# A recommender tower on one core: projection on row halves, one spread copy, a turned result row, and more unread products

### Which function is being tuned?

```python
x = layer_norm(dense_t @ Wd.T, gd, bd)
y = layer_norm(jnp.einsum('bnd,ed->bne', sparse_t, Ws), gs, bs)   # 26 rows -> E = 128
y = jnp.einsum('bne,pn->bep', y, Wsi)                              # 26 -> PROJ = 32
y = layer_norm(y, gsi, bsi)
T = jnp.concatenate([x[:, None, :], jnp.swapaxes(y, 1, 2)], axis=1)
Z = jnp.einsum('bnd,bmd->bnm', T, T)
out = layer_norm(Z[:, TRIL_I, TRIL_J] @ Wl.T, gl, bl)              # z, 384 columns kept
...
h = jnp.concatenate([z, r_dense_t], axis=1)
h = jnp.maximum(h @ W_top1 + b_top1, 0.0)
h = jnp.maximum(h @ W_top2 + b_top2, 0.0)
y = h @ W_top3
```

### What was edited?

The projection runs as products on halves of TensorE's 128 rows, with `tile_position` (0, 0) and (64, 0). For each half, a product with the bias (float32r operands, high and low parts in separate rows) starts the sum and a float32 product of 64 rows with the weights ends it. Both halves are issued together. ScalarE copies the spread rows once, 128 partitions wide. VectorE prepares the bias parts at the start, and one more memset is made on GpSimd. The result column of a tile is turned by VectorE in blocks of 32x32, and the store takes 4 rows of 32 values. `keep_clock` takes a list of widths and is called at five places of the last periods.

```diff
-            for h in range(HALVES):
-                b = slice((1 - h) * D, (2 - h) * D)
-                sp.dma_start(proj_w[b, h, :], bs_rows).then_inc(s_bs, 16)
+            sp.dma_start(bs_sb[:], bs_rep).then_inc(s_bs, 16)
...
-                sp.wait_ge(s_y, t + 1)
-                sp.dma_start(out[:, t * P:(t + 1) * P].rearrange("o p -> p o"), y[:, t:t + 1]).then_inc(s_out, 16)
+                sp.wait_ge(s_y_t, t + 1)
+                sp.dma_start(out[:, t * P:(t + 1) * P].rearrange("o (q b) -> (o q) b", b=32), y_t[::32, t, :])\
+                  .then_inc(s_out, 16)
...
-            def project(g, h):
-
-                if g == 0 and h == 0:
-                    pe.wait_ge(s_bs, 16 * HALVES)
-                    pe.wait_ge(s_shift, HALVES)
-                    pe.wait_ge(s_x_n, TILES)
-                n = HALVES * g + h
-                pe.wait_ge(s_spr, n + 1)
-                if g:
-                    pe.wait_ge(s_terms, n - 1)
-                pe.matmul(proj_ps[h][:], proj_w[:, h, :], spr[:, g % 2, h, :], start=True, stop=True)\
-                  .then_inc(s_proj, 1)
+            def project(g):
+
+                if g == 0:
+                    pe.wait_ge(s_bias_w, 1)
+                    pe.wait_ge(s_shift, 1)
+                    pe.wait_ge(s_x_n, TILES)
+                    pe.wait_ge(s_dt, TILES // 2)
+                for h in range(HALVES):
+                    a = slice(h * D, (h + 1) * D)
+                    if g:
+                        pe.wait_ge(s_terms, HALVES * (g - 1) + h + 1)
+                    pe.matmul(proj_ps[h][:], bias_w[a, :], bias_v[a, :], start=True, stop=False, tile_position=(h * D, 0))
+                pe.wait_ge(s_spr, g + 1)
+                for h in range(HALVES):
+                    a = slice(h * D, (h + 1) * D)
+                    pe.matmul(proj_ps[h][:], proj_w[a, :], spr[a, g % 2, :], start=False, stop=True,
+                              tile_position=(h * D, 0)).then_inc(s_proj, 1)
...
-            def keep_clock():
+            def keep_clock(columns):
 
                 pe.wait_ge(s_prod, BLOCKS_ALL)
-                for _ in range(CLOCK_PRODUCTS):
-                    pe.matmul(gram_ps[:], ident, wl[:, 0, :], start=True, stop=True)
+                for n in columns:
+                    pe.matmul(gram_ps[:, 0:n], ident, wl[:, 0, 0:n], start=True, stop=True)
...
                 for g in blocks(p - 1):
-                    project(g, 0)
+                    project(g)
                 for g in blocks(p):
                     gram_rows(g)
                 for t in tiles(p - 5):
                     turn_feats(t, 0)
+                    if t == TILES - 1:
+                        keep_clock((256,))
                 for t in tiles(p - 6):
                     turn_feats(t, 1)
                 for t in tiles(p - 7):
                     turn_z(t)
-                for g in blocks(p - 1):
-                    project(g, 1)
+                    if t == TILES - 1:
+                        keep_clock((256,))
...
                     if t == TILES - 1:
-                        keep_clock()
+                        keep_clock((512, 512, 256))
...
                 for g in blocks(p - 1):
+                    if g == BLOCKS_ALL - 1:
+                        keep_clock((512, 512))
                     pair(g)
+                    if g == BLOCKS_ALL - 1:
+                        keep_clock((512, 256))
...
-                for h in range(HALVES):
-                    a = slice(h * D, (h + 1) * D)
-                    act.copy(spr[a, g % 2, h, :], spread_ps[a, :]).then_inc(s_spr, 1)
+                act.copy(spr[:, g % 2, :], spread_ps[:]).then_inc(s_spr, 1)
...
+            dve.wait_ge(s_bs, 16)
+            dve.tensor_copy(bs_high[:], bs_sb[:]).then_inc(s_bs_high, 1)
+            dve.wait_ge(s_bs_high, 1)
+            dve.tensor_tensor(bs_low[:], bs_sb[:], bs_high[:].bitcast(F32), ALU.subtract).then_inc(s_bs_low, 1)
+            dve.tensor_scalar(bs_part[:], bs_high[:].bitcast(F32), c("high_w"), None, ALU.mult).then_inc(s_bs_part, 1)
+            dve.wait_ge(s_bs_low, 1)
+            dve.wait_ge(s_bs_part, 1)
+            dve.scalar_tensor_tensor(bias_w[:], bs_low[:], c("low_w"), bs_part[:], ALU.mult, ALU.add).then_inc(s_bias_w, 1)
             dve.wait_ge(s_wsi_c, 2)
...
-                                         accum_out=y[:, t:t + 1]).then_inc(s_y, 1)
+                                         accum_out=y[:, t, 0:1]).then_inc(s_y, 1)
+                dve.wait_ge(s_y, t + 1)
+                dve.transpose(y_t[:, t, :], y[:, t, :]).then_inc(s_y_t, 1)
```

More of the change, by code:

```diff
@@ L11 @@
 F32 = mybir.dt.float32
+F32R = mybir.dt.float32r
 I32 = mybir.dt.int32
@@ L41 @@
 SUM_CHUNKS = (0, CHUNKS - 1)
-CLOCK_PRODUCTS = 2
 def new_gathers(j):
@@ L87, with build @@
 CON, CONS = columns([("ident", P), ("centre", P), ("pick_i", 5 * PROJ), ("pick_j", 5 * PROJ), ("is_x", CHUNKS),
-                     ("not_x", 5), ("spread", int(SPREAD_AT[-1])), ("sum_rows", CHUNKS)])
-def build(nc, table, ids, dense, consts, vecs, bs_rows, wd_t, ws2, wsi_rep, wl_t, w1_t, w2_t, top_rep, out):
+                     ("not_x", 5), ("spread", int(SPREAD_AT[-1])), ("sum_rows", CHUNKS),
+                     ("high_w", 1), ("low_w", 1), ("high_v", 1), ("low_v", 1)])
+def build(nc, table, ids, dense, consts, vecs, bs_rep, wd_t, ws2, wsi_rep, wl_t, w1_t, w2_t, top_rep, out):
     with ExitStack() as ctx:
@@ L112, in build @@
         gram = sb("gram", [P, P])
-        proj_w = sb("proj_w", [P, HALVES, E])
-        sum_row = sb("sum_row", [P, PROJ])
+        proj_w = sb("proj_w", [P, E])
+        bs_sb = sb("bs_sb", [P, E])
+        bs_high = sb("bs_high", [P, E], F32R)
+        bs_low = sb("bs_low", [P, E])
+        bs_part = sb("bs_part", [P, E])
+        bias_w = sb("bias_w", [P, E], F32R)
+        sum_high = sb("sum_high", [P, PROJ], F32R)
+        sum_low = sb("sum_low", [P, PROJ])
+        sum_part = sb("sum_part", [P, PROJ])
+        sum_parts = sb("sum_parts", [P, PROJ])
+        bias_v = sb("bias_v", [P, COLS], F32R)
         wsi_raw = sb("wsi_raw", [P, GATHERS, PROJ])
@@ L153, in build @@
         emb_n = sb("emb_n", [P, 2, GATHERS, HALVES * D])
-        spr = sb("spr", [P, 2, HALVES, COLS])
+        spr = sb("spr", [P, 2, COLS])
         sq = sb("sq", [E, MB, PROJ])
@@ L176, in build @@
         h2_w = sb("h2_w", [P, H2])
-        y = sb("y", [P, TILES])
+        y = sb("y", [P, TILES, 32])
+        y_t = sb("y_t", [P, TILES, 32])
         s_ids, s_con, s_vec, s_ws, s_wsi, s_bs, s_dense, s_wd, s_wl, s_w1z, s_w2, s_out = map(sem, (
@@ L189, in build @@
             "s_wsi_mean", "s_wsi_m", "s_wsi_c", "s_spread", "s_shift_ps", "s_shift"))
-        s_sum_row = sem("s_sum_row")
+        s_sum_high, s_sum_low, s_sum_part, s_sum_parts, s_bs_high, s_bs_low, s_bs_part, s_bias_w = map(sem, (
+            "s_sum_high", "s_sum_low", "s_sum_part", "s_sum_parts", "s_bs_high", "s_bs_low", "s_bs_part", "s_bias_w"))
         s_pair_v, s_aux_ij, s_aux_w, s_wl_aux_ps, s_wl_aux, s_wl_g = map(sem, (
@@ L206, in build @@
             "s_z_t"))
-        s_top, s_h1_ps, s_h1, s_h2_ps, s_y = map(sem, ("s_top", "s_h1_ps", "s_h1", "s_h2_ps", "s_y"))
+        s_top, s_h1_ps, s_h1, s_h2_ps, s_y, s_y_t = map(sem, ("s_top", "s_h1_ps", "s_h1", "s_h2_ps", "s_y", "s_y_t"))
         def c(name):
@@ L277, in _ @@
             pool.memset(aux_w[:], 0.0).then_inc(s_zeroed, 1)
+            pool.memset(y[:], 0.0).then_inc(s_zeroed, 1)
             pool.wait_ge(s_idx, 1)
@@ L299, in _ @@
             pe.transpose(proj_ps[0][:, 0:P], ws_cg[:], ident).then_inc(s_proj_ps, 1)
-            pe.wait_ge(s_zeroed, 7)
+            pe.wait_ge(s_zeroed, 8)
             pe.wait_ge(s_wsi_c, 1)
@@ L306, in _ @@
             pe.wait_ge(s_dense, 16 * TILES)
-            pe.wait_ge(s_proj_w, HALVES)
+            pe.wait_ge(s_proj_w, 1)
             for t in range(TILES):
@@ L342, in sum_x @@
                 pe.wait_ge(s_xt, 1)
-                pe.wait_ge(s_sum_row, 1)
+                pe.wait_ge(s_sum_low, 1)
                 for t in range(TILES):
@@ L388, in spread_rows @@
                 if g:
-                    pe.wait_ge(s_spr, HALVES * g)
+                    pe.wait_ge(s_spr, g)
                 mine = [k for k, s in enumerate(SPREADS) if s[0] == j]
@@ L542, in _ @@
                 for g in blocks(p - 1):
+                    if g == BLOCKS_ALL - 1:
+                        keep_clock((512, 512))
                     pair(g)
+                    if g == BLOCKS_ALL - 1:
+                        keep_clock((512, 256))
         @block.scalar
         def _(act):
-            act.wait_ge(s_zeroed, 7)
+            act.wait_ge(s_zeroed, 8)
             act.activation(x_std[:, 0:1], eps[:], ACT.Sqrt).then_inc(s_warm, 1)
@@ L558, in _ @@
             act.wait_ge(s_proj_ps, 1)
-            for h in range(HALVES):
-                a = slice(h * D, (h + 1) * D)
-                act.copy(proj_w[a, h, :], proj_ps[0][a, 0:E]).then_inc(s_proj_w, 1)
```

(26 more changed lines are left out.)

### What does the profiler show before the change?

One profiled execution on the slowest core, in us unless ns is written; L12 is line 12 of the kernel. 1 busy time (PEld: TensorE's weight loads), 2 busy tenths in 40 slices (PEclk: granted clock), 3 DMA queues, 4 the chain that ended last, 5 costly groups with the idle time before them and its releaser, 6 DMA issues.

```text
span 186.6 us, 4323 instructions
## 1 busy us (share of the span) xinstructions
PE 153.2 (82%) x1653; PEld 99.6 (53%) x1653; DVE 104.8 (56%) x263; ACT 96.3 (52%) x242; POOL 101.7 (55%) x115
## 2 busy tenths in 40 slices
PE   1497699998889998899899898999999895797910
PEld 1385466464646465686655477674547663332800
DVE  0758846727696747757692957578475936202100
ACT  3373536646856765856556485746557572203200
POOL 6777877777787777777787777787600000000000
PEclk9999979999999999999999999999999999579996
DMA  4943445433111111111363111117400000000000
GB/s 95 245 141 135 100 130 134 114 87 108 28 32 28 25 28 31 25 28 29 23 27 34 26 28 31 24 29 23 26 11 0 7 0 4 0 0 0 0 0 0
DMA packets 9492, 8.56 MB, mean 46 GB/s; under 512 B 4480, under 2 KB 6400, under 8 KB 9472
## 3 DMA queue, kind: packets, MB, share of 16 engines
q0 software_dynamic: 3328, 3.41, 14.5%
q1 hardware_dynamic: 6144, 4.88, 9.4%
HBM read 8.28 MB, written 0.00 MB: 44 GB/s over the span
## 4 chain that ended last, share of the span: by engine, by line
PE 45%; DVE 16%; ACT 13%; issue 12%; POOL 7%; DMA 3%; ACTq 0%; DVEq 0%
PE bank L408 9%; POOL emb L285 7%; PE bank L421 6%; PE bank L393 6%; PE bank L453 5%; PE bank L378 5%; PE bank L480 5%; ACT sq L647 5%; DVE var_p L866 4%; DVE terms L885 3%; PE bank L367 2%; PE bank L354 2%; DVE emb_n L856 2%; DVE prod L834 2%; ACT spr L614 2%
## 5 line engine op out<-in xcount | busy, mean ns | idle before, releaser
L285 POOL DMA_INDIRECT emb<-in_table,idx x104 | 100.0, 962 | 32.4 <-issue 31.4
L866 DVE TENSOR_REDUCE var_p<-sq 128x16 f32<-128x512 f32 x32 | 21.8, 682 | 33.7 <-ACT sq L647 33.5
L408 PE MATMUL bank<-spr,proj_w 128*128 128x512 f32 x64 | 33.6, 610 | 0.0
L614 ACT COPY spr<-bank 64x512 f32<-64x512 f32 x32 | 18.6, 581 | 23.1 <-PE bank L393 21.8
L647 ACT ACTIVATE sq<-bank 128x512 f32<-128x512 f32 x32 | 19.1, 597 | 14.5 <-PE bank L408 14.5
L393 PEld LDWEIGHTS bank<-spread,emb_n 128*128 128x128 f32 x128 | 19.1, 190 | 13.7 <-DVE emb_n L856 13.2
L393 PE MATMUL bank<-spread,emb_n 128*128 128x192 f32 (+4 forms) x128 | 21.3, 310 | 4.6 <-DVE emb_n L856 4.6
L453 PE MATMUL bank<-wl_g,feats_t 128*128 128x512 f32 x40 | 21.9, 671 | 1.0 <-ACT feats_t L682 1.0
L885 DVE TENSOR_TENSOR terms<-bank,rstd_p 128x512 f32<-128x512 f32 x32 | 20.6, 685 | 0.5
L378 PEld LDWEIGHTS bank<-gram,emb_t 128*128 128x128 f32 x104 | 13.6, 199 | 13.3 <-ACT emb_t L605 12.8
L378 PE MATMUL bank<-gram,emb_t 128*128 128x128 f32 x104 | 16.3, 297 | 1.5 <-ACT emb_t L605 1.5
(11 more groups left out here) (105 smaller groups left out, 170.3 us busy)
## 6 DMA issues: line engine op xcount, KB each, us to landing
emb<-in_table,idx POOLq DMA_INDIRECT x104, 2.8
w<-in_w_t SPq DMA_DIRECT2D x5, 256.0 KB, 2.7
wl<-in_wl_t SPq DMA_DIRECT2D x5, 256.0 KB, 2.6
dense_sb<-in_dense SPq DMA_DIRECT2D x4, 128.0 KB, 3.0
w<-in_w_t SPq DMA_DIRECT2D x4, 128.0 KB, 2.2
top<-in_top_rep SPq DMA_DIRECT2D x1, 256.0 KB, 2.7
wsi_raw<-in_wsi_rep SPq DMA_DIRECT2D x1, 208.0 KB, 3.7
con<-in_consts SPq DMA_DIRECT2D x1, 205.5 KB, 3.8
```

The costliest lines, as they stand in the source:

```text
L285: pool.indirect_dma_start(emb[:, t, i, h * D:(h + 1) * D], None, table, bass.IndirectOffsetOnAxis(ap=idx[:, at:at + 1], axis=0),).then_inc ...
L408: pe.matmul(proj_ps[h][:], proj_w[:, h, :], spr[:, g % 2, h, :], start=True, stop=True)\
L614: act.copy(spr[a, g % 2, h, :], spread_ps[a, :]).then_inc(s_spr, 1)
L866: dve.tensor_reduce(var_p[:, a], sq[:, a, :], AX.X, ALU.add).then_inc(s_var_p, 1)
```

### How fast was the old version?

| | |
|---|---|
| time, median of 3 runs | 188.44 us (186.51 to 188.93) |
| profiled execution | 188.37 us, span 186.6 us |
| mean granted TensorE clock | 0.963 |
| TensorE (PE) busy | 153.2 us, 82% |
| VectorE (DVE) busy | 104.8 us, 56% |
| ScalarE (ACT) busy | 96.3 us, 52% |
| GpSimd (POOL) busy | 101.7 us, 55% |

### Faster or slower?

Run time went down by 3.4%.

The changed kernel takes 181.19 us (median of 4 runs, 180.26 to 182.25), against 187.66 us (4 runs, 186.51 to 188.93) of the kernel before, measured beside it: a ratio of 0.9656, 95% interval 0.9563 to 0.9749. The profiled execution has a span of 179.8 us at a mean granted clock of 0.979.

A forecast was written before the change was run, and what follows sets the result against it. No engine alone was taken to fill a period; the order from turned rows through Gram products, variances and normalised rows to spread products did. 188.4 - 2.5 - 3.0 + 0.35 - 3.5 + 0.25 + 0.3 = 180.3 us, range 176.0 to 185.0.

The forecast's parts named there:

- The store: End of the program: four rows of 32 finish sooner than single elements; 3.5 us off, less 0.25 for VectorE's turn.
- The clock: Behind the loop, last wide products: unread products in the waits before them hold the clock; 3 us less with the transposes.
- Unread products that hold up the last pair products: Behind the loop: the first unread products come too late for the last pair products, costing about 0.35 us.
- The loop: Middle periods: row halves overlap and one copy replaces two; 0.15 us a period saved, 2.5 us in all.
- the way to a loss that the forecast named: Projection: halves do not overlap, 0.4 us more a period; store and clock give only 4, ending at 190; slower 0.05.
- The bias products: Projection in each period: the new products give back 0.2 to 0.4 us of the fp32 work saved on TensorE.
- The single copy: ScalarE in each period: one full copy of the spread rows replaces two half copies, 0.6 us less.
- The gathers as a limit: Loop: the last gather's issue and landing, set against its turn, allow a gain of at most about 5 us.
- The start: Start of the kernel: VectorE waits for the bias, a loss of 0.3 us.

### Why was the prediction right in its sum and wrong in the loop?

The prediction was 180.3 us, in a range of 176.0 to 185.0; 181.19 us were measured. The main cause of the gain is the result store: with the turned result row alone the kernel took 180.53 us against 186.43 us, and the wait for the last store fell from 7.3 to 1.0 us. The sum came out by luck, because two terms missed in opposite directions: the store gave more than forecast, and the loop lost where a gain was forecast. Measured beside the changed kernel, the one before took 187.66 us, so the gain was 6.5 us where 8.1 were forecast.

By the medians the three parts, each alone, come to -5.9 us (the store), -2.2 (the unread products) and +2.0 (the projection), -6.1 in all. By the ratios they come to -4.8, -1.0 and +2.6, with wide intervals. So the shares rest on the traces more than on the times.

- **The store, -3.5 forecast, too small.** In the traces the stretch from the last weighted sum (the VectorE instruction that makes the last tile's results) to the end of the program shrank from 8.48 to 2.68 us, 5.8 with the turn on VectorE already paid (0.21 us). The forecast had no row for a store of four rows of 32 values and took half of the 7.3 us off; that size is the step that failed. A last store of 32 single elements in place of 128 waited 2.5 us, four rows of 32 wait 1.0 us: a single element costs 0.05 us, and most of the 7.3 us was their number. The Trainium skill, "DMA: Bandwidth & Descriptors", section "Rules for kernel authors", says that a non-contiguous last dimension becomes one descriptor per element. The traces agree: the last store shows 144 packets with 128 elements and 48 with 32, so 96 elements less are 96 packets less; the four rows show 8.
- **The clock, -3.0 forecast, right between two traces.** The granted clock was 0.69 in the 11 us that followed the last pair products (0.50, which is 1.2 GHz, in the 5 us from 160 to 165) and is 1.00 (2.4 GHz) there now; from those products to the last z statistics, which follow the last wide products, it is 8.74 us in place of 11.75. With the unread products alone the medians fell by 2.2 us, ratio 0.9948 (0.9900 to 0.9997). Without them the clock falls for a varying time: the six passes of the last wide products took 5.49 us in one trace and 4.37 in another, against 2.84 with them.
- **Unread products that hold up the last pair products, +0.35 forecast, 0.24 measured, but hidden in the changed kernel.** With the unread products alone the pair products started 0.30 us after VectorE's terms end, and the stretch from the last turn to them grew from 15.02 to 15.26 us. In the changed kernel they start 0.05 us after the terms end, as before the change, because the terms come later there: the unread passes end at 158.90 us, the terms at 159.01.
- **The loop, -2.5 forecast, wrong in its sign.** The halves do overlap: four passes of 64 rows take 1.02 us, as two of 128 rows did. The Trainium skill, "TensorEngine Tiling (Array Packing)", section "Theoretical Speedup", gives up to twice the rate for a dimension of up to 64, here the contraction. The trace agrees: TensorE's fp32 work in the projection fell from 33.6 to 16.4 us. So the way to a loss that the forecast named, halves that do not overlap, is not what happened. Yet the loop's 13 periods from the third turn of gathered rows to the last took 111.82 us in place of 110.29, and with the projection part alone the kernel took 188.43 us against 186.43 us, ratio 1.0137 (1.0032 to 1.0241). The step that failed was to credit busy time saved as 0.15 us a period and only to mention that the first squares start later. The period is a circle: pair products, turn, projection, first squares, variances and products in VectorE's fixed order, terms, pair products again. In the first period of a tile the way from turn to first squares grew from 1.61 to 2.04 us, the way from there to the pair products stayed at 5.90, and the period grew by 0.46 us. The saved passes lay mostly behind the first squares and beside VectorE. The bias products, forecast at 0.2 to 0.4 us a period, are 0.42 us on the chain and stand in that stretch. Without the bias products the 13 periods took 109.03 us, with each issued twice 115.28 us. So the row halves and the single copy together are worth 1.3 us over these periods, and the separate bias takes 2.8 back.
- **The single copy, 0.6 us a period.** ScalarE's copy to `spr` fell from 18.6 to 9.4 us in all, off the chain: at 142.84 us it starts, takes 0.58, and the bias products start only at 144.28, with pair products and a turn before them. ScalarE's wait for pair products grew meanwhile, from 7.6 us in all to 15.9. The copy was not tried alone.
- **The gathers as a limit, forecast at about 5 us of gain.** It was never reached: the last gather is issued at 133.19 us, and the last turn is later than before.
- **The start, +0.3 forecast.** The third turn came 0.2 us later. In the other kernels it came between 30.6 and 32.2 us, with the new preparation and without it, so nothing of the 0.3 us is shown.

### What carries over to other kernels?

Before a tail of the program is tuned, look at the wait behind its last store: a column of 128 single values, one for each partition, kept this program waiting for 7.3 us, and a 0.2 us turn on VectorE brought that to 1.0. Work saved on a busy engine is worth what lies on the circle from period to period; add up what stands between two events of that circle before and after, and count a product that was free in an old one (here the bias in unused rows) as new work once it has to stand alone. A sum that comes out right can hold two wrong terms, so each part is worth one run by itself.

### What was not expected of the hardware?

After its store of 128 single elements of 4 bytes the program waited 7.3 us, though the trace shows all of the store's 144 packets within 1.1 us of its issue and none in the rest of the wait; 32 elements took 2.5 us and 4 rows of 128 bytes 1.0 us. What fills the rest of the wait is not shown. And the clock's fall near the end is not a fixed cost: in the four kernels without the added unread products, whose work there is the same, the six passes took 5.49 us twice, 4.37 and 4.46 us once each, in one trace of each kernel. Why the clock comes back earlier in two of them is open.
